# Half of V made by seven block products instead of eight on the odd cores

### What does this kernel compute?

```python
h = layernorm(x)                      # x: 4 sequences, 4096 tokens, 2048 features
q, k, v = h @ Wq, h @ Wk, h @ Wv      # 16 heads of 128; v is 4096 x 2048 for each sequence
s = (q k^T) * tril(ones)              # masked scores are 0, not -inf
o = softmax(s / T**0.5) v
x = x + layernorm(o @ Wo)
g, u = (layernorm(x) @ gate_w.T) * gate_s, (layernorm(x) @ up_w.T) * up_s
x = x + layernorm(((silu(g) * u) @ down_w.T) * down_s)
```

### What was edited?

Only the program of the odd cores changes. The first pass makes quarter 0 of every tile and quarter 1, four tiles behind at most; its last four jobs of quarter 1 end it. A second pass over 16 pairs of token tiles makes quarters 2 and 3. The two tiles, the two halves of the 2048 features and the two quarters form 2x2 blocks, and each pair takes seven block products (`vproduct`) of 8 matmuls each, in three PSUM banks. Their operands are sums of blocks: of the weights once (`v_weights`, VectorE), of xT for each pair (`v_sum`, VectorE, 4 of 128x1024 bf16). VectorE adds the products with five additions, each of a PSUM bank (128x512) and an SBUF tile, three of them into the store buffers; ScalarE makes two copies of a bank. Quarter 3 of the weights has its own place now, that of the x buffers `xs`, and is loaded in two halves at the end of the first pass; quarter 2 is asked for at tile 16 instead of after tile 4. The first projection weights wait for the last pair: the first two loads for its first product, the third for its end, since they lie where quarter 3 was.

The same loads and stores of V remain. The new semaphores, the count of stores, and the wait of the first V loads of attention are left out of the diff:

```diff
@@ -25,6 +25,9 @@
 DFORM = (4, 5, 2, 6)
 UNITS = range(1, 12)
 NPRO = 6
+NVP = NX // 2
+VORD = (0, 6, 5, 3, 4, 1, 2)
+VLAST = (6, 0, 5, 3, 4, 1, 2)
 
 BASE = 16512
 A0 = BASE + 131072
@@ -59,12 +62,12 @@
         self.pro = [[(u, 0) for u in range(NPRO)], [(u, 1) for u in range(NPRO)]]
         self.it = {}
         if self.odd:
+            done = NPRO
             for u in range(NPRO, NX):
-                js = [(u, 0), (u, 1)]
-                if u >= 8:
-                    js.append((u - 8, 2))
-                self.it[u] = js
-            self.tail = [(u, 2) for u in range(24, NX)] + [(u, 3) for u in range(NX)]
+                upto = u + 1 - max(0, min(4, (u - 8) // 4))
+                self.it[u] = [(u, 0)] + [(v, 1) for v in range(done, upto)]
+                done = upto
+            self.tail = [(u, 1) for u in range(done, NX)]
         else:
             for u in range(NPRO, SPLIT):
                 self.it[u] = [(u, 0), (u, 1)]
...
+
+    def vbanks(self, m):
+
+        return (2, 3, 4) if m % 2 else (6, 7, 5)
+
+    def vq(self, m, r):
+
+        return 7 * m + (VLAST if m == NVP - 1 else VORD).index(r) + 1
 
     def v_before(self, bank):
 
@@ -382,7 +397,14 @@
 
     c.xT = {1: sb("xT_o", BASE, 16 * 4096, BF16), 0: sb("xT_e", BASE, 16 * 2304, BF16)}
     c.wv = [sb(f"wv{q}", A0 + q * 16384, 8192, BF16) for q in range(3)]
-    c.wv3 = {1: c.wv[0], 0: sb("wv3_e", BASE + 73728, 8192, BF16)}
+    c.wv3 = {1: sb("wv3_o", A0 + 49152, 8192, BF16), 0: sb("wv3_e", BASE + 73728, 8192, BF16)}
+    c.vT1 = sb("vT1", A0 + 65536, 4096, BF16)
+    c.vT2 = sb("vT2", A0, 4096, BF16)
+    c.vT4 = sb("vT4", A0 + 8192, 4096, BF16)
+    c.vS = [sb(f"vS{k}", A0 + 16384 + k * 2048, 1024, BF16) for k in range(4)]
+    c.vs = [sb(f"vs{k}", A0 + 24576 + k * 2048, 512, F32) for k in range(2)]
+    c.vv = sb("vv", A0 + 28672, 512, F32)
+    c.vw = sb("vw", A0 + 30720, 512, F32)
     c.vfrow = sb("vfrow", BASE + 90112, 2048, F32)
     c.xs = [sb(f"xs{s}", A0 + 49152 + s * 8192, 2048, F32) for s in range(2)]
 
...
@@ -529,6 +551,53 @@
     odd = K.odd
     xT = c.xT[odd][:].rearrange("p (i t) -> p i t", i=16)
     wv = [c.wv[0], c.wv[1], c.wv[2], c.wv3[odd]]
+
+    def vproduct(m, r):
+
+        a, b = 2 * m, 2 * m + 1
+        xa, xb = (xT[:, :, u * 128:(u + 1) * 128] for u in (a, b))
+        S1, S2, S3, S4 = (t[:].rearrange("p (i t) -> p i t", i=8) for t in c.vS)
+        X, Y, Z = K.vbanks(m)
+        x, w, bank = {0: (xa[:, 0:8], c.wv[2][:, 0:4096], X),
+                      1: (xa[:, 8:16], c.wv[2][:, 4096:8192], X),
+                      2: (S4, c.wv3[1][:, 4096:8192], Y),
+                      3: (xb[:, 8:16], c.vT4[:], Z),
+                      4: (S1, c.vT1[:], Y),
+                      5: (S2, c.vT2[:], Y),
+                      6: (S3, c.wv3[1][:, 0:4096], Z)}[r]
+        if r in (0, 5, 6):
+            if m < 2:
+                E.wait_ge(S["vfree"], K.v_before(bank))
+            elif r == 0:
+                E.wait_ge(S["vfree"], K.nv + m - 1)
+            elif r == 5:
+                E.wait_ge(S["vd"], 5 * (m - 1))
+            else:
+                E.wait_ge(S["vd"], 5 * (m - 2) + 3)
+        if r == 0:
+            E.wait_ge(S["wv2"], 16)
+            E.wait_ge(S["tfree"], NX)
+        elif r == 6:
+            E.wait_ge(S["vt"], 2)
+            E.wait_ge(S["vx"], 4 * m + 1)
+        elif r == 5:
+            E.wait_ge(S["vt"], 3)
+            E.wait_ge(S["vx"], 4 * m + 3)
+        elif r == 3:
+            E.wait_ge(S["vt"], 4)
+            E.wait_ge(S["vd"], 5 * m + 1)
+        elif r == 4:
+            E.wait_ge(S["vd"], 5 * m + 2)
+        elif r == 1:
+            E.wait_ge(S["vs"], m + 1)
+        else:
+            E.wait_ge(S["wv3b"], 16)
+            E.wait_ge(S["vd"], 5 * m + 4)
+            E.wait_ge(S["vx"], 4 * m + 4)
+        for k in range(8):
+            t = E.matmul(c.ps[:, bank * 512:bank * 512 + 512], x[:, k], w[:, k * 512:(k + 1) * 512],
+                         start=k == 0 and r in (0, 5, 6), stop=k == 7, skip_group_check=r not in (0, 5, 6))
+        t.then_inc(S["vq"], 1)
 
     def transposes(u):
         E.wait_ge(S["nrm"], u + 1)
@@ -596,12 +665,19 @@
             vjob(uu, q)
     for u, q in K.tail:
         vjob(u, q)
+    if odd:
+        for m in range(NVP):
+            for r in VLAST if m == NVP - 1 else VORD:
+                vproduct(m, r)
 
 
     def bank_of(job):
 
         before = K.prev[job]
-        if before is None:
+        if before is None and odd:
+            E.wait_ge(S["vfree"], K.nv + NVP - 1)
+            E.wait_ge(S["vd"], 5 * (NVP - 1))
+        elif before is None:
             E.wait_ge(S["vfree"], K.v_before(K.bank[job]))
         elif before[0] == "kq":
             E.wait_ge(S["kq"], before[1] + 1)
@@ -631,7 +707,9 @@
         if g == 0 or K.need[g] > max(K.need[0:g]):
             E.wait_ge(S["kq"], K.need[g])
         if g == 0:
-            E.wait_ge(S["vfree"], K.nv)
+            E.wait_ge(S["vfree"], K.nv + NVP if odd else K.nv)
+            if odd:
+                E.wait_ge(S["vd"], 5 * NVP)
             E.wait_ge(S["tfree"], K.nk)
         if g >= 2:
             E.wait_ge(S["edone"], g - 1)
@@ -916,6 +994,71 @@
     if not odd:
         E.wait_ge(S["tfull"], NX)
         E.tensor_copy(c.xsf[:], c.ps[:, 0:16]).then_inc(S["xsd"], 1)
+
+    def v_weights():
+        B11, B21 = c.wv[2][:, 0:4096], c.wv[2][:, 4096:8192]
+        B12, B22 = c.wv3[1][:, 0:4096], c.wv3[1][:, 4096:8192]
+        E.wait_ge(S["wv2"], 16)
+        E.wait_ge(S["wv3"], 16)
+        E.wait_ge(S["tfull"], NX)
+        E.tensor_tensor(c.vT1[:], B12, B11, op=ALU.subtract).then_inc(S["vt"], 1)
+        E.wait_ge(S["wv3b"], 16)
+        E.tensor_tensor(B12, B22, B12, op=ALU.subtract).then_inc(S["vt"], 1)
+        E.wait_ge(S["vfull"], K.vpos[NX - 1, 0] + 1)
+        E.wait_ge(S["vt"], 1)
+        E.tensor_tensor(c.vT2[:], B22, c.vT1[:], op=ALU.subtract).then_inc(S["vt"], 1)
+        E.wait_ge(S["vt"], 3)
+        E.tensor_tensor(c.vT4[:], B21, c.vT2[:], op=ALU.subtract).then_inc(S["vt"], 1)
+
+    def v_sum(m, k):
+        xa, xb = (xT[:, :, u * 128:(u + 1) * 128] for u in (2 * m, 2 * m + 1))
+        S1, S2, S3, S4 = (t[:].rearrange("p (i t) -> p i t", i=8) for t in c.vS)
+        if m > 0:
+            E.wait_ge(S["vq"], K.vq(m - 1, {3: 6, 1: 4, 2: 5, 4: 2}[k]))
+        if k == 3:
+            E.tensor_tensor(S3, xa[:, 0:8], xb[:, 0:8], op=ALU.subtract).then_inc(S["vx"], 1)
+        elif k == 1:
+            E.tensor_tensor(S1, xb[:, 0:8], xb[:, 8:16], op=ALU.add).then_inc(S["vx"], 1)
+        elif k == 2:
+            E.wait_ge(S["vx"], 4 * m + 2)
+            E.tensor_tensor(S2, S1, xa[:, 0:8], op=ALU.subtract).then_inc(S["vx"], 1)
+        else:
+            E.wait_ge(S["vx"], 4 * m + 3)
+            E.tensor_tensor(S4, xa[:, 8:16], S2, op=ALU.subtract).then_inc(S["vx"], 1)
+
+    def v_pair(m):
+        X, Y, Z = (c.ps[:, b * 512:(b + 1) * 512] for b in K.vbanks(m))
+        s = c.vs[m % 2][:]
+        E.wait_ge(S["vs"], m + 1)
+        E.wait_ge(S["vq"], K.vq(m, 6))
+        E.tensor_tensor(c.vw[:], Z, s, op=ALU.add).then_inc(S["vd"], 1)
+        E.wait_ge(S["vq"], K.vq(m, 5))
+        E.tensor_tensor(c.vv[:], Y, s, op=ALU.add).then_inc(S["vd"], 1)
+        if m + 1 < NVP:
+            v_sum(m + 1, 3)
+        E.wait_ge(S["vq"], K.vq(m, 3))
+        E.wait_ge(S["vd"], 5 * m + 2)
+        E.wait_ge(S["vst0"], 16 * ((K.nv + 3) // 4 + m))
+        E.tensor_tensor(c.vst[0][:], Z, c.vv[:], op=ALU.add).then_inc(S["vd"], 1)
+        E.wait_ge(S["vq"], K.vq(m, 4))
+        E.wait_ge(S["vst1"], 16 * ((K.nv + 2) // 4 + m))
+        E.tensor_tensor(c.vst[1][:], Y, c.vw[:], op=ALU.add).then_inc(S["vd"], 1)
+        if m + 1 < NVP:
+            v_sum(m + 1, 1)
+            v_sum(m + 1, 2)
+        E.wait_ge(S["vq"], K.vq(m, 2))
+        E.wait_ge(S["vst3"], 16 * (K.nv // 4 + m))
+        E.tensor_tensor(c.vst[3][:], Y, s, op=ALU.add).then_inc(S["vd"], 1)
+        if m + 1 < NVP:
+            v_sum(m + 1, 4)
+
+    if odd:
+        v_weights()
+        E.wait_ge(S["vfull"], K.nv)
+        for k in (3, 1, 2, 4):
+            v_sum(0, k)
+        for m in range(NVP):
+            v_pair(m)
 
 
     zs = 0
@@ -1410,6 +1553,34 @@
     if pend:
         vstore()
 
+    def v_out(m, k):
+        u, q, n = ((2 * m + 1, 2, 3), (2 * m + 1, 3, 4), None, (2 * m, 3, 5))[k]
+        E.wait_ge(S["vd"], 5 * m + n)
+        E.dma_start(vscr[q, :, u, :], c.vst[k][:]).then_inc(S[f"vst{k}"], 16)
+
+    def v_pair(m):
+        X = c.ps[:, K.vbanks(m)[0] * 512:(K.vbanks(m)[0] + 1) * 512]
+        if m >= 2:
+            E.wait_ge(S["vd"], 5 * (m - 1))
+        E.wait_ge(S["vq"], K.vq(m, 0))
+        if m == 0:
+            E.wait_ge(S["vfull"], K.nv)
+        E.activation(c.vs[m % 2][:], X, AF.Identity).then_inc(S["vs"], 1)
+        if m > 0:
+            v_out(m - 1, 3)
+        v_out(m, 0)
+        v_out(m, 1)
+        E.wait_ge(S["vq"], K.vq(m, 1))
+        E.wait_ge(S["vst2"], 16 * ((K.nv + 1) // 4 + m))
```

(43 more changed lines are left out.)

### Where does the old version spend its time?

The page is one execution under the profiler, slowest core; times in us unless marked ns, Lnnn a source line. Parts: engine busy times, 40 slices in busy tenths (PEclk is TensorE's granted clock), DMA queues, the critical chain, the costliest instruction groups (busy, mean ns, idle before and its releaser), DMA issues.

```text
span 3495.2 us, 53451 instructions; the slowest of 8 cores (3384.7 to 3495.2 us)
## 1 busy us (share of the span) xinstructions
PE 3389.7 (97%) x17692; PEld 1682.7 (48%) x17692; DVE 2043.0 (58%) x2701; ACT 1322.5 (38%) x1734; POOL 354.3 (10%) x673
## 2 busy tenths in 40 slices
PE   6999999999999999999989999999999999999997
PEld 3444444544544555555544455666444444444443
DVE  3332005787877888887785666666445444433446
ACT  3333115776666777777772321111000222111001
POOL 1100001111111111111111221111000000000002
PEclk9999999999999999999999999999999999999998
DMA  8433517776776665577955578666787776544557
GB/s 209 140 124 108 116 37 90 133 127 133 134 133 126 128 143 139 140 136 103 110 171 175 185 228 249 236 238 239 216 268 216 229 218 211 152 154 148 152 153 272
DMA packets 237698, 578.23 MB, mean 165 GB/s; under 512 B 109744, under 2 KB 126128, under 8 KB 211120
## 3 DMA queue, kind: packets, MB, share of 16 engines
q1 hardware_dynamic: 194016, 402.74, 37.3%
q0 software_dynamic: 21840, 148.91, 24.3%
q10 hardware_dynamic: 21568, 23.08, 2.1%
HBM read 544.26 MB, written 210.76 MB: 216 GB/s over the span
## 4 chain that ended last, share of the span: by engine, by line
PE 87%; DMA 6%; DVE 4%; issue 2%; ACT 1%; POOL 0%; SPq 0%; DVEq 0%; ACTq 0%; POOLq 0%
PE ps L791 24%; PE ps L623 16%; PE ps L573 12%; PE ps L844 12%; PE ps L661 7%; PE ps L641 7%; PE ps L736 6%; DMA vh<-vscr 2%; DVE acc L948 1%; DMA gr<-guc 1%; DMA xs<-x 1%; PE ps L538 1%; DMA sdw<-vh 1%; DMA fscr<-fb 0%; PE ps L711 0%
## 5 line engine op out<-in xcount | busy, mean ns | idle before, releaser
L1429 ACT ACTIVATE P<-ps 128x1024 bf16<-128x1024 f32 (+2 forms) x752 | 738.3, 984 | 371.9 <-PE ps L641 299.1
L948 DVE TENSOR_TENSOR acc<-acc,P 128x1024 f32<-128x1024 f32 (+4 forms) x752 | 743.9, 989 | 84.3 <-ACT P L1429 14.2
L623 PE MATMUL ps<-xT_o,wr_o 128*128 128x512 bf16 (+1 forms) x3072 | 752.2, 371 | 2.3 <-ACT kh L1420 0.4
L791 PE MATMUL ps<-z,gw 128*128 128x512 bf16 x2464 | 533.8, 380 | 3.9 <-DMA gw<-sgu 3.9
L573 PE MATMUL ps<-wv,xT_o 128*128 128x512 bf16 x2048 | 451.9, 382 | 7.6 <-DMA wv<-wv 7.6
L623 PEld LDWEIGHTS ps<-xT_o,wr_o 128*128 128x128 bf16 x3072 | 298.4, 98 | 313.5 <-issue 14.8
L661 PE MATMUL ps<-P,vh 128*128 128x512 bf16 (+1 forms) x1760 | 434.0, 340 | 6.8 <-POOL P L1678 6.3
L641 PE MATMUL ps<-qh_o,kh 128*128 128x512 bf16 (+1 forms) x1760 | 434.3, 341 | 4.7 <-ACT P L1429 4.1
L791 PEld LDWEIGHTS ps<-z,gw 128*128 128x128 bf16 x2464 | 241.5, 98 | 296.1 <-issue 6.6
L573 PEld LDWEIGHTS ps<-wv,xT_o 128*128 128x128 bf16 x2048 | 200.1, 98 | 245.4 <-issue 13.6
L844 PE MATMUL ps<-dw,F 128*128 128x512 bf16 x1232 | 267.2, 379 | 0.0
(11 more groups left out here) (132 smaller groups left out, 2540.5 us busy)
## 6 DMA issues: line engine op xcount, KB each, us to landing
guc<-gu POOLq DMA_DIRECT2D x44, 1024.0 KB, 13.8
gr<-guc SPq DMA_DIRECT2D x44, 1024.0 KB, 8.6
gw<-sgu SPq DMA_DIRECT2D x88, 512.0 KB, 4.5
dw<-sdw SPq DMA_DIRECT2D x80, 512.0 KB, 5.0
sgu<-gs POOLq DMA_DIRECT2D x66, 512.0 KB, 5.9
gw<-guc SPq DMA_DIRECT2D x66, 512.0 KB, 4.9
xs<-x SPq DMA_DIRECT2D x30, 1024.0 KB, 5.3
dw<-dwc SPq DMA_DIRECT2D x60, 512.0 KB, 4.9
```

The lines of the kernel that those rows point to most:

```text
L623: t = E.matmul(c.ps[:, b:b + w], c.wr[odd][n % 3][:, i * 128:(i + 1) * 128], xT[:, i, src:src + w], start=i == 0, stop=i == 15)
L791: t = E.matmul(c.ps[:, bk:bk + w].rearrange("p (t c) -> p t c", c=128), wt[:, gu * 1024 + k * 128:gu * 1024 + (k + 1) * 128], zf[:, k], st ...
L948: E.tensor_tensor(c.acc[:, dst:dst + w], c.acc[:, dst:dst + w], P[:, src:src + w], op=ALU.add).then_inc(S["zs"], 1)
L1429: E.activation(c.P[g % 6][:, 0:nc], c.ps[:, b:b + nc], AF.Exp, scale=1.0 / 64.0).then_inc(S["edone"], 1)
```

### How long did it take before?

| what | before |
|---|---|
| time, median of 3 runs | 3489.22 us (3482.98 to 3489.89) |
| profiled execution, its time | 3497.05 us |
| profiled execution, span of the slowest core (5) | 3495.2 us |
| spans of the odd cores 1, 3, 5, 7 | 3494.2, 3492.5, 3495.2, 3489.1 us |
| spans of the even cores 0, 2, 4, 6 | 3389.6, 3384.7, 3389.5, 3387.2 us |
| PE busy, core 5, whole span | 3389.7 us (97%) |
| PE busy, core 5, 0 to 60 us and 60 to 120 us | 30.72 and 60.00 us |
| PE busy, core 4, 0 to 60 us and 60 to 120 us | 23.88 and 51.07 us |
| first matmul of the Q projection, core 5 | 507.61 us |
| V jobs on core 5 (L573) | 2048 matmuls |
| granted TensorE clock, core 5, mean | 0.990 |

### What was predicted before the run?

The odd cores were taken to set the time, bound by TensorE in the V stage. The sum was 3489 - 27.6 us of removed matmuls + 3 us of costs = 3464 us, range 3457 to 3477 us.

### Faster or slower?

About level: a run takes 0.49% less time than it did.

| what | before | after |
|---|---|---|
| time, median of 7 runs | 3487.8 us | 3473.35 us |
| ratio of after to before, 95% interval | | 0.9951 (0.9939 to 0.9963), about 17 us less |
| odd cores, mean of their spans over the timed runs, two sessions | 3482.3 and 3482.0 us | 3459.9 and 3460.4 us |
| standard deviation of these spans | 3.9 and 4.6 us | 8.3 and 6.7 us |
| first matmul of the Q projection, cores 1, 3, 5, 7 | 507.3, 507.5, 507.6, 507.3 us | 482.6, 483.4, 483.8, 483.6 us |

The comparisons leave out executions in which the cores of a die ran at a lower clock than the others, as in those of 3914.6 and 3508.16 us among the seven of the changed kernel.

What follows compares the result with a forecast made beforehand.

Steps and rivals of the forecast that it cites:

- Which cores count: Whole kernel: odd cores at about 3490 us set the time; even ones at most 3390 us, about 100 us to spare.
- What is removed: Second half of V: 1024 matmuls become 896, so 128 x 0.216 = 27.6 us of TensorE time go.
- Gaps around the additions: Second pass of V: VectorE's sums and additions leave only small TensorE gaps, 1 to 3 us over the pass.
- 6 expected: Each pair in the second pass: four sums and five additions give VectorE 6 us, half of the pair.
- The weights of the first projection: End of V: asked for 10 us before use, they should land in 5 to 8 us; 0 to 5 us of waiting.
- The first pass, 0 to 3 us: First pass of V: two jobs a tile, 7.8 us instead of 11.2 us, leave less time for x; cost 0 to 3 us.
- The give-back: Start of the first pass: the later load of quarter 2 gives some time back, no size stated.
- the sum's 24.6: V stage: the net saving, 27.6 us of removed matmuls less 3 us of costs.
- the three terms behind the 3 us of costs: V stage: gaps 1 to 3 us, first projection weights 0 to 5 us, first pass 0 to 3 us.
- all of it on the path: Odd cores, V stage to kernel end: the 27.6 us of TensorE time removed all lie on the path.
- The road to a slower kernel: First pass bound by x: 1.5 us lost on each of 24 tiles, 36 us, giving 3500 us; chance of slower 0.03.
- The even core's 9 lost microseconds: Sign for an x-bound first pass: at two jobs a tile the even core lost 9 us of 60.

Runs made afterwards that it cites:

- the new first pass alone: Kernel before with the changed first pass and its weight load, plain jobs for quarters 2 and 3, no block products: ratio to before 1.0012 (0.9994 to 1.0029).
- the first of the two runs: Changed kernel, late load kept, with the even cores held back by 112 extra matmuls (24.2 us) between V and first projection: 3475.0 us, ratio to before 0.9952.

### Why was the prediction right in its direction and its size was off?

- **Which cores count.** The prediction took the odd cores, which have some 100 us more than the even ones, as those that set the time. That was right: even cores ended near 3374 us and set no end, nor did they when they were held back by 24 us of extra matmuls and ended 15 us later.
- **What is removed.** An eighth of the second half of V, 128 matmuls of 0.216 us, was removed, and this is the main cause of the outcome. With an eighth product computed in each pair of tiles, and all else as changed, the V stage ended at 512.3 us instead of 483.35 us, and the odd cores took 3487.3 us instead of 3459.9 us in the mean (27.6 us of matmuls).
- **Gaps around the additions, 1 to 3 us expected.** There were none. A pair took 12.10 us, 56 x 0.216. VectorE had 6.2 us of work for it (6 expected), and no product waited for an addition.
- **The weights of the first projection, 0 to 5 us expected.** No wait: asked for 10 us ahead, they landed in 6.9 us in the median.
- **The first pass, 0 to 3 us, less something given back by the later load of a weight quarter.** It took 3.6 us, but the cause was not the pace of two jobs a tile: the late load itself took them. It stretched the load of an x tile to 14.2 to 14.8 us, PE stood 2.3 to 2.9 us on each odd core, and on one of the four it then ran at 0.79 and 0.78 of the clock for 8 us. With that load back at its old place and nothing else changed, the V stage ended at 479.5 us, 27.9 us before the old end, and PE had no wait in that stage after its first 60 us. The give-back did not come: both kernels had reached tile 7 at the same time, 84.5 us before and 84.7 us after. The load had been moved from a place where PE had other work to one where it had not.
- **Some luck in the sum.** The V stage gave 24.1 us, close to the sum's 24.6. Of the three terms behind the 3 us of costs, two came to nothing and the third was larger than its range, for a reason that it did not name.
- **The step that failed: that time saved in the V stage arrives whole at the end ("all of it on the path").** The sum stopped at the V stage: 3489 - 27.6 + 3. A term for the cores' spread behind it was missing. The mean of the odd cores' spans fell by 22.4 and 21.6 us in two sessions, 1.7 and 2.7 us less than the V stage gave. The time, however, is that of the slowest core, and the cores spread more: the standard deviation of their spans was 8.3 and 6.7 us, before 3.9 and 4.6 us. In the mean of the runs the kernel's time lay 5.5 us above the odd mean before (3487.8 and 3482.3 us) and 9.8 us above it after (3469.7 and 3459.9 us); in the second session 7.4 and 8.3 us. So the timed gain was 17 us (0.9951, 0.9939 to 0.9963), and in the second session about 21 us (3489.4 to 3468.7 us).
- **What sets the cores apart.** In attention it is PE's wait for the V of a head, 1.2 to 23.9 us a core: over 36 cores each microsecond of it goes with 1.47 us of attention, since the clock is lower behind such waits. The part behind attention differs by another 20 us, 1641.1 to 1661.3 us, by waits of its own. That the change makes these waits longer is not shown. For `vh` they were 10.3 us in the mean of the odd cores before and 11.1 and 8.1 us in two profiles of the changed kernel, and attention took 1327.2 us before and 1329.2 and 1325.8 us after. The execution profiled before was a long one, with its odd cores at 3489 to 3495 us against 3482 us in the mean of the timed runs, so that these profiles can't locate a loss of 2 or 3 us.
- **What stays open.** Why the odd cores spread more than before. To enter attention earlier is not needed for it: with the new first pass alone, where the V stage ended at 511.5 us, 4 us later than before, the standard deviation was 7.7 us. That it is the distance to the even cores was tested by holding these back 24 to 28 us. The odd mean moved by -1.4 and +1.6 us, the waits for `vh` got longer and not shorter, and the spread grew to 12.2 and 10.8 us. So the loss is not simply one of being ahead of the even cores, though the first of the two runs does not exclude 3 us, and the even cores' place has some effect on the spread. Which transfers collide was not tried. Whether the gain is nearer to 17 or to 21 us stays open as well.
- **The road to a slower kernel, a first pass bound by x.** It did not come about: with the third weight quarter out of the way, two jobs a tile, 7.8 us, ran without a wait. The even core's 9 lost microseconds between 60 and 120 us were not a measure of the odd one's.

### What carries over to other kernels?

Where TensorE runs without gaps and VectorE has time left, seven block products for eight can pay all of their matmuls. Here VectorE was busy 17.9 us of the last 217.6 us of V before, and 94.6 us of the 193.5 us of the second pass after, with each addition placed one product ahead of its reader. Count the products, then check that every other engine's work for a block fits in the block's time. A load that is moved has to be costed at the place that it moves to: put it where the engine that waits for the other loads has work in reserve. And where the time is that of the slowest of several cores, look at all of them and at the stages behind the changed one; here 24 us gained in one stage were 17 to 21 us at the end.

### What did the runs show of the hardware?

- A wait can cost more than itself: over 36 cores attention grew by 1.47 us for each microsecond that PE waited for `vh`, and PE's busy time for the same matmuls was 1294.2 us on a core with 1.2 us of such waits and 1304.5 us on one with 23.9 us.
- It need not: in the V stage of the changed kernel the granted clock was 0.79 and 0.78 in two stretches of 4 us at and behind a wait of 2.3 us on core 5, and 1.00 at and behind waits of 2.4, 2.9 and 2.7 us on cores 1, 3 and 7.
- Beside a weight load of 2 MB an x load of 1 MB took 14.2 to 14.8 us on the four odd cores, against 5.3 us in the median, and ScalarE waited 6 us for a store of 128 KB.
- Cores whose program did not change moved as well: the even cores' mean fell by 4.7 us (between two sessions) and by 3.9 us (within one) when only the odd cores' program changed.
